# A gated recurrence on 8 cores: high parts of the products taken from early estimates of r and hh, with banks of their own

## The chip, the cores and the metric

One Trainium2 chip, all 8 cores, each with 16 of the 128 sequences; no core talks to another. The metric is device microseconds of the slowest core, the median of several runs.

## What is computed

A GRU-like recurrence over T = 64 steps with 256 features, and the input added at the end. Cut to what matters:

```
vz = cond @ C_z + b_z ;  vr = cond @ C_r + b_r ;  vh = cond @ C + b
xz, xr, xh = x @ W_z, x @ W_r, x @ W
for t in range(64):
    z  = sigmoid(xz[t] + h @ U_z + vz)
    r  = sigmoid(xr[t] + h @ U_r + vr)
    hh = tanh(xh[t] + (r * h) @ U + vh)
    h  = (1 - z) * h + z * hh
    y[t] = x[t] + h
```

All of it is float32 and has to come out near float32 accuracy.

## The kernel before

Features lie on the 128 partitions in two halves (`m` of the output, `k` of the input); a step's state is 128 x 32 (two halves of 16 sequences). To keep accuracy with fast matmuls, every factor is split in two parts: weights `u_hi`, `u_lo` and moving tensors such as `rh_hi` (float16, the rounded value) and `rh_lo` (float16, the exact value less `rh_hi`). A product needs three groups of four matmuls (2 halves x 2 halves): high weights by high part, low weights by high part, high weights by low part. Groups whose moving tensor lies in a zero-padded frame write 48 columns (L269, `times_u_framed`), the others 16 (L261, `times_u`).

The input products x @ W are made in chunks of 16 steps. Each gate and chunk has a PSUM bank (`pre`, two parities of three gates). ScalarE first seeds a bank with v (L402, 128x512), then 36 matmuls of 256 columns per chunk (L291, `project`) add the products for the next chunk; 2 or 3 of them are issued in each step of the loop as fillers (`FILLERS`). There are none in the last chunk, t = 48 to 63. The matmuls with U add on top of these sums.

A step t in the order written out for each engine:

- TensorE: waits for `rh_hi`, H by `rh_hi` (`u_hi`, `u_lo`), waits for `rh_lo`, H by `rh_lo` (L261), fillers; then for the next step's R gate: `s_hi`, `s_lo`, `q_hi`, then `u_lo` by `h_hi`, then `q_lo` (L261, its end releases r); then Z with `h_hi` and `h_lo` (12 matmuls), a filler. 44 matmuls with U in all.
- ScalarE: r (L438), z (L441), keep = 1 - z (L443), hh (L447), each as soon as its sums are in; seeds and the rounding of x (L394) stand behind hh.
- VectorE: `rh_hi` (L527), `rh` (L528), `rh_lo` (L530); `s_hi` (L549), `s` = keep*h (L550), `s_lo` (L552); `q_hi`, `q` = z*hh (L533, both); `h_hi` (L561), `q_lo` (L563), `h_new` (L566), `h_lo` (L568). 12 operations of 128x32; behind them in some steps the low part of x (L577) and, every fourth step, the output of four steps (L538, 128x128).

```
            dve.wait_ge(x_plus_s_ready, 1)
            dve.wait_ge(q_made, 2 * t + 1)
            result(y_sb[:, t], q[:], x_plus_s[:])
```

Of the kernel before, what the change touches and what calls it, by code (L numbers as in the profile page):

```python
# [31 lines left out]
P = 128  # L32
# [19 lines left out]
HI_HI, LO_HI, HI_LO = range(3)  # L52

# [6 lines left out]
def gated_recurrence(nc, x, small, u_all, w_all, c_all, out):  # L60
# [5 lines left out]
    with ExitStack() as ctx:  # L66
# [43 lines left out]
        keep = sb("keep", [P, NC, B])  # L110
        rh, rh_lo = sb("rh", [P, NC, B]), sb("rh_lo", [P, NC, B], F16)
        s, q, q_lo = sb("s", [P, NC, B]), sb("q", [P, NC, B]), sb("q_lo", [P, NC, B], F16)
        x_plus_s = sb("x_plus_s", [P, NC, B])

        FRAMED = ("rh_hi", "s_hi", "s_lo", "q_hi", "h_hi", "h_lo")
        frames = sb("frames", [P, len(FRAMED), NC, FRAME], F16)
        framed = {name: frames[:, i] for i, name in enumerate(FRAMED)}
        rh_hi, s_hi, s_lo, q_hi, h_hi, h_lo = (framed[name][:, :, EDGE:EDGE + B] for name in FRAMED)
# [7 lines left out]
        hh = hh_ps[:, 0:NC * B].rearrange("p (m b) -> p m b", m=NC)  # L126
        bound_ps = r_ps[:, 0:3]
# [8 lines left out]
        def sums_beside(t, g, m):  # L136

            bank = pre[t // CHUNK % 2][g][:].rearrange("p t m b -> p (t m b)")
            at = (t % CHUNK * NC + m) * B  # L140
            if at + B + EDGE <= CHUNK * NC * B:
                return bank[:, at:at + B + EDGE], slice(EDGE, FRAME)
            return bank[:, at - EDGE:at + B], slice(0, EDGE + B)
# [7 lines left out]
        def scale_of(what, g):  # L151
# [13 lines left out]
        banks_marked = sem("banks_marked")  # L165
        u_max_ready = sem("u_max_ready")
# [12 lines left out]
        seeded = [sem(f"seeded{g}") for g in range(3)]  # L179

# [3 lines left out]
        hh_summed = sem("hh_summed")  # L184
        r_ready = sem("r_ready")
        gates_ready = sem("gates_ready")
        hh_ready = sem("hh_ready")
        rh_made, rh_lo_ready = sem("rh_made"), sem("rh_lo_ready")
        s_made, s_lo_ready = sem("s_made"), sem("s_lo_ready")
        q_made, q_lo_ready = sem("q_made"), sem("q_lo_ready")  # L190
        h_made, h_lo_ready = sem("h_made"), sem("h_lo_ready")
# [13 lines left out]
        MARKED_LAST = 3 + R  # L205

        FILLERS = {}
        for c in range(1, CHUNKS):
            steps = range(max(1, (c - 1) * CHUNK), c * CHUNK)
# [46 lines left out]
        def _(pe):  # L256
# [15 lines left out]

            def project(c, products):

                mm = None
                for g, m, part, k in products:
                    weights, moving = ((w_hi, x_hi), (w_lo, x_hi), (w_hi, x_lo))[part]
                    if m == 0 and k == 0:
                        if part == HI_HI:

                            pe.wait_ge(seeded[g], c + 1)
                            if g == PART_GATES[part][0] or c == 0:
                                pe.wait_ge(x_hi_ready, c + 1)
# [4 lines left out]
                        elif part == HI_LO and (g == PART_GATES[part][0] or c == 0):  # L288

                            pe.wait_ge(x_lo_ready[c], 1 if c == 0 else CHUNK // GROUP)  # L290
                    mm = nc.tensor.matmul(chunk_sums(c, g, m), weights[:, g, k, m * P:(m + 1) * P],  # L291
                                          chunk_of(moving, c)[:, :, k],
                                          start=False, stop=False, skip_group_check=True)
                return mm
# [39 lines left out]

            for g, summed in ((Z, z_summed), (H, hh_summed)):
                project(0, FIRST_PRODUCTS[g]).then_inc(summed, 1)
            project(0, FIRST_PRODUCTS[R])

            for t in range(T - 1):
                todo, products = FILLERS.get(t, (0, []))  # L340
                if t:

                    pe.wait_ge(rh_made, 2 * (t - 1) + 1)
                    times_u_framed(t, H, u_hi, "rh_hi")
                    times_u_framed(t, H, u_lo, "rh_hi")
                    pe.wait_ge(rh_lo_ready, t)
                    times_u(t, H, u_hi, rh_lo, last=True).then_inc(hh_summed, 1)
                    project(todo, products[:-1])

                    pe.wait_ge(s_made, 2 * (t - 1) + 1)  # L350
                    times_u_framed(t + 1, R, u_hi, "s_hi")
                    pe.wait_ge(s_lo_ready, t)
                    times_u_framed(t + 1, R, u_hi, "s_lo")
                else:

                    pe.wait_ge(u_hi_ready[R], 1)
                    pe.wait_ge(u_lo_ready[R], 1)

                pe.wait_ge(q_made, 2 * t + 1)  # L360
                times_u_framed(t + 1, R, u_hi, "q_hi")
                if t:
                    pe.wait_ge(h_made, 2 * (t - 1) + 1)
                high = "h_hi" if t else "q_hi"
                times_u_framed(t + 1, R, u_lo, high)
                pe.wait_ge(q_lo_ready, t + 1)
                times_u(t + 1, R, u_hi, q_lo, last=True).then_inc(r_summed, 1)
                if t == 0:

                    for g in (Z, H):  # L370
                        pe.wait_ge(u_hi_ready[g], 1)
                        pe.wait_ge(u_lo_ready[g], 1)

                times_u_framed(t + 1, Z, u_hi, high)
                times_u_framed(t + 1, Z, u_lo, high)
                if t:
                    pe.wait_ge(h_lo_ready, t)
# [257 lines left out]
```

## Time and profile before

| | |
|---|---|
| median of 3 runs | 163.9 us (162.89 to 163.95) |
| the profiled execution | 163.94 us |
| its span, slowest core (6) | 162.1 us (the cores: 158.4 to 162.1) |
| PE (matmul) busy | 153.1 us, 94% of the span |
| PEld (weight load) busy | 125.2 us, 77% |
| DVE (VectorE) busy | 122.5 us, 76% |
| ACT (ScalarE) busy | 52.8 us, 33% |

The span is the time from the first to the last instruction of one core; some 1.8 us of the execution lie around it. Matmuls overlap in the pipeline and the end of each is modelled, so a PE busy of 94% doesn't mean an array that is full. In the rows below a merged row stands for several instructions of one kind: its start is the first one's.

### The profile page before, as it was taken

The page shows a single profiled execution, that of the slowest core. Times are in us where ns is not written, and L with a number is a line of the kernel's source. Part 1 is how long each engine was busy: PE and PEld are TensorE (multiplying, and loading weights), DVE is VectorE, ACT ScalarE, POOL GpSimd, SP SyncE. Part 2 cuts the span into 40 slices and gives each one's busy share as a digit, 9 for nine tenths or more (in the row PEclk, how much of TensorE's full clock was granted, in tenths as well). Part 3 has the DMA queues.
Part 4 walks back from the last instruction along what each step waited for, and adds up shares of the span by engine and source line. Part 5 has one row for each costly group of instructions (what it writes and reads, how often), then busy time and mean ns, then how long its engine had stood idle before and what let it go on. Part 6 is the DMA issues. An engine that isn't in the chain of part 4 may idle for free.

```text
span 162.1 us, 7052 instructions; the slowest of 8 cores (158.4 to 162.1 us)
## 1 busy us (share of the span) xinstructions
PE 153.1 (94%) x2951; PEld 125.2 (77%) x2951; DVE 122.5 (76%) x804; ACT 52.8 (33%) x274; POOL 3.9 (2%) x7
## 2 busy tenths in 40 slices
PE   8496999999999999999999999999999899999993
PEld 2385998888788787878787878787887688888883
DVE  0453548888787888888788888887888788787874
ACT  3015245322333553223334542233323223322231
POOL 2006000000000000000000000000000000000000
PEclk9955589999999999999999999999999955555555
DMA  5789000000000010000000100000000100000100
GB/s 146 195 156 341 8 4 2 4 6 0 4 6 0 9 64 0 4 6 0 4 4 0 71 4 2 4 4 4 2 4 4 65 4 0 6 4 0 53 0 20
DMA packets 2911, 4.92 MB, mean 30 GB/s; under 512 B 704, under 2 KB 832, under 8 KB 2880
## 3 DMA queue, kind: packets, MB, share of 16 engines
q1 hardware_dynamic: 2880, 4.48, 9.9%
q8 instruction: 23, 0.38, 1.0%
q14 instruction: 8, 0.07, 0.1%
HBM read 3.43 MB, written 1.05 MB: 28 GB/s over the span
## 4 chain that ended last, share of the span: by engine, by line
PE 87%; DMA 6%; DVE 2%; SPq 2%; issue 1%; ACT 1%; DVEq 0%
PE pre L269 57%; PE pre L291 17%; PE pre L261 10%; DMA c_raw<-c 6%; PE r_ps L308 1%; SPq L225 1%; SPq L228 1%; PE pre L300 1%; DVE frames L527 0%; ACT r_ps L438 0%; DVE frames L552 0%; DVE rh_lo L530 0%; SPq L229 0%; SPq L226 0%; DVE frames L549 0%
## 5 line engine op out<-in xcount | busy, mean ns | idle before, releaser
L269 PE MATMUL pre<-frames,u_hi 128*128 128x48 f16 x1500 | 93.6, 192 | 1.9 <-DVE frames L527 0.5
L269 PEld LDWEIGHTS pre<-frames,u_hi 128*128 128x128 f16 x1500 | 63.5, 100 | 20.1 <-DVE frames L527 1.8
L269 PE MATMUL pre<-frames,u_lo 128*128 128x48 f16 x756 | 52.5, 190 | 0.0
L269 PEld LDWEIGHTS pre<-frames,u_lo 128*128 128x128 f16 x756 | 34.3, 100 | 3.1
L438 ACT ACTIVATE r_ps<-pre 128x32 f32<-128x32 f32 x63 | 11.5, 182 | 52.3 <-PE pre L261 52.3
L447 ACT ACTIVATE hh_ps<-pre 128x32 f32<-128x32 f32 x64 | 11.6, 182 | 29.2 <-PE pre L261 26.9
L527 DVE TENSOR_TENSOR frames<-r_ps,h_all 128x32 f16<-128x32 f32 x63 | 12.0, 191 | 10.7 <-ACT r_ps L438 9.3
L533 DVE SCALAR_TENSOR_TENSOR frames<-z,hh_ps 128x32 f16<-128x32 f32 x63 | 11.8, 188 | 8.9 <-ACT hh_ps L447 3.1
L441 ACT ACTIVATE z<-pre 128x32 f32<-128x32 f32 x64 | 12.6, 197 | 13.7 <-PE pre L269 11.8
L261 PE MATMUL pre<-rh_lo,u_hi 128*128 128x16 f16 x252 | 16.5, 174 | 0.0
L261 PE MATMUL pre<-q_lo,u_hi 128*128 128x16 f16 x256 | 16.0, 171 | 0.0
L291 PE MATMUL pre<-x_lo,w_hi 128*128 128x256 f32 x48 | 15.0, 361 | 0.0
L291 PE MATMUL pre<-x_hi,w_lo 128*128 128x256 f32 x48 | 14.9, 359 | 0.0
L291 PE MATMUL pre<-x_hi,w_hi 128*128 128x256 f32 x48 | 14.8, 365 | 0.0
L530 DVE TENSOR_TENSOR rh_lo<-rh,frames 128x32 f16<-128x32 f32 x63 | 12.1, 192 | 2.2
L552 DVE TENSOR_TENSOR frames<-s,frames 128x32 f16<-128x32 f32 x62 | 11.9, 192 | 2.1
L568 DVE TENSOR_TENSOR frames<-h_all,frames 128x32 f16<-128x32 f32 x62 | 11.9, 192 | 2.1
L261 PEld LDWEIGHTS pre<-rh_lo,u_hi 128*128 128x128 f16 x252 | 10.7, 99 | 2.9
L549 DVE TENSOR_TENSOR frames<-keep,h_all 128x32 f16<-128x32 f32 x62 | 11.9, 192 | 1.0
L443 ACT ACTIVATE keep<-pre 128x32 f32<-128x32 f32 x63 | 12.1, 192 | 0.0
L561 DVE TENSOR_TENSOR frames<-s,frames 128x32 f16<-128x32 f32 x62 | 11.9, 192 | 0.0
L550 DVE TENSOR_TENSOR s<-keep,h_all 128x32 f32<-128x32 f32 x62 | 11.4, 184 | 0.0
(49 smaller groups left out, 139.2 us busy)
## 6 DMA issues: line engine op xcount, KB each, us to landing
x_sb<-x_t SPq DMA_DIRECT2D x4, 256.0 KB, 7.9
u_raw<-u SPq DMA_DIRECT2D x3, 256.0 KB, 3.8
c_raw<-c SPq DMA_DIRECT2D x3, 256.0 KB, 5.9
w_raw<-w SPq DMA_DIRECT2D x3, 256.0 KB, 9.7
out<-y_sb SPq DMA_DIRECT2D x3, 256.0 KB, 2.1
out<-y_sb SPq DMA_DIRECT2D x1, 192.0 KB, 1.9
out<-y_sb SPq DMA_DIRECT2D x1, 48.0 KB, 1.6
small_sb<-small SPq DMA_DIRECT2D x1, 19.0 KB, 5.2
```

The source lines that it names most:

```text
L261: mm = nc.tensor.matmul(sums(t, g)[:, m], weights[:, g, k, m * P:(m + 1) * P], moving[:, k], start=False, stop=last and k == NC - 1, skip_ ...
L269: mm = nc.tensor.matmul(out_wide, weights[:, g, k, m * P:(m + 1) * P], framed[name][:, k, part], start=False, stop=False, skip_group_check ...
L291: mm = nc.tensor.matmul(chunk_sums(c, g, m), weights[:, g, k, m * P:(m + 1) * P], chunk_of(moving, c)[:, :, k], start=False, stop=False, s ...
L441: nc.scalar.activation(z[:], sums(t, Z), ACT.Sigmoid, scale=back_z).then_inc(gates_ready, 1)
L443: nc.scalar.activation(keep[:], sums(t, Z), ACT.Sigmoid, scale=minus_back_z).then_inc(gates_ready, 1)
L527: nc.vector.tensor_tensor(rh_hi[:], r, h_all[:, t - 1], ALU.mult).then_inc(rh_made, 1)
L530: nc.vector.tensor_tensor(rh_lo[:], rh[:], rh_hi[:], ALU.subtract).then_inc(rh_lo_ready, 1)
L533: nc.vector.scalar_tensor_tensor(out=place, in0=z[:], scalar=STATE, in1=hh, op0=ALU.mult, op1=ALU.mult).then_inc(q_made, 1)
L549: nc.vector.tensor_tensor(s_hi[:], keep[:], h_old, ALU.mult).then_inc(s_made, 1)
L552: nc.vector.tensor_tensor(s_lo[:], s[:], s_hi[:], ALU.subtract).then_inc(s_lo_ready, 1)
L561: nc.vector.tensor_tensor(h_hi[:], s[:], q_hi[:], ALU.add).then_inc(h_made, 1)
L568: nc.vector.tensor_tensor(h_lo[:], h_new, h_hi[:], ALU.subtract).then_inc(h_lo_ready, 1)
```

## The change

It makes high parts early, from estimates:

- A second half of the banks `r_ps` and `hh_ps` (columns 256 to 511) holds guess sums for 8 steps. ScalarE copies the projected sums into it, four steps at a time (`seed_guess`, 128x128). TensorE adds one group of four matmuls, `u_hi` by the high part only (`times_u_guess`). From these sums ScalarE makes `hh_guess` and `r_guess`.
- `h_hi` becomes s + z*hh_guess, made before the exact hh is there; `h_lo` = q - (h_hi - s), so that the two add up to the exact state. `rh_hi` becomes r_guess * h; `rh_lo` = r*h - rh_hi, with the exact r.
- The parts of s and q go, and with them their framed matmuls. R and Z now take `h_hi` with `u_hi` and `u_lo`, then `h_lo`.
- The fillers sit around `rh_lo`'s matmuls, and for t > 48 one matmul of zeros, 512 columns wide, stands there into a bank that nothing reads any more. Seeds move to steps 0, 1 and 3 of a chunk, the rounding of x to step 13.
- keep is made ahead of z. One further matmul of zeros, 256 columns, marks each guess half in the preamble.

```diff
+        def guess_sums(t, g, n=1):
+            at = t % (2 * GROUP) * NC * B
+            return guess_half[g][:, at:at + n * NC * B]
...
+            def times_u_guess(t, g, name):
+                for k in range(NC):
+                    for m in range(NC):
+                        out_wide, part = guess_beside(t, g, m)
+                        mm = nc.tensor.matmul(out_wide, u_hi[:, g, k, m * P:(m + 1) * P], framed[name][:, k, part],
+                                              start=False, stop=False, skip_group_check=True)
+                return mm
...
+            for t in range(1, T - 1):
                 todo, products = FILLERS.get(t, (0, []))
...
+                pe.wait_ge(rh_hi_ready, t)
+                pe.wait_ge(guess_seeded[H], min(1 + (t + 1) // GROUP, T // GROUP))
+                times_u_guess(t, H, "rh_hi").then_inc(hh_guess_summed, 1)
+                times_u_framed(t, H, u_hi, "rh_hi")
+                times_u_framed(t, H, u_lo, "rh_hi")
+                project(todo, products[:2])
+                pe.wait_ge(rh_lo_ready, t)
+                times_u(t, H, u_hi, rh_lo, last=True).then_inc(hh_summed, 1)
+                project(todo, products[2:])
+                if t > T - CHUNK:
+
+                    zeros(FREE_LAST)
+
+                pe.wait_ge(h_hi_ready, t + 1)
+                pe.wait_ge(guess_seeded[R], min(1 + (t + 2) // GROUP, T // GROUP))
+                times_u_guess(t + 1, R, "h_hi").then_inc(r_guess_summed, 1)
+                times_u_framed(t + 1, R, u_hi, "h_hi")
+                times_u_framed(t + 1, R, u_lo, "h_hi")
+                times_u_framed(t + 1, Z, u_hi, "h_hi")
+                times_u_framed(t + 1, Z, u_lo, "h_hi")
+                pe.wait_ge(h_lo_ready, t + 1)
+                times_u(t + 1, R, u_hi, h_lo, last=True).then_inc(r_summed, 1)
+                times_u_framed(t + 1, Z, u_hi, "h_lo").then_inc(z_summed, 1)
...
                 act.wait_ge(z_summed, t + 1)
-                nc.scalar.activation(z[:], sums(t, Z), ACT.Sigmoid, scale=back_z).then_inc(gates_ready, 1)
                 if t:
+                    nc.scalar.activation(keep[:], sums(t, Z), ACT.Sigmoid, scale=minus_back_z).then_inc(keep_ready, 1)
+                nc.scalar.activation(z[:], sums(t, Z), ACT.Sigmoid, scale=back_z).then_inc(z_ready, 1)
+
+                if 0 < t < T - 1:
+                    act.wait_ge(hh_guess_summed, t)
+                    nc.scalar.activation(hh_guess[:].rearrange("p m b -> p (m b)"), guess_sums(t, H), ACT.Tanh, scale=back_h).then_inc(hh_guess_ready, 1)
+
+                if t == 1 or t % GROUP == GROUP - 2 and t + GROUP < T:
+
+                    act.wait_ge(rh_ready, t)
...
                 act.wait_ge(hh_summed, t + 1)
                 nc.scalar.activation(hh, sums(t, H), ACT.Tanh, scale=back_h).then_inc(hh_ready, 1)
 
+                if t == 0 or t % GROUP == GROUP - 2 and t + GROUP < T:
+
+                    act.wait_ge(q_ready, t + 1)
+                    seed_guess((t + GROUP - 1) // GROUP, H)
...
+                if at in SEED_STEPS and c + 1 < CHUNKS:
+                    seed(c + 1, SEED_STEPS[at])
+
+                if 0 < t < T - 1:
+                    act.wait_ge(r_guess_summed, t)
+                    nc.scalar.activation(r_guess[:].rearrange("p m b -> p (m b)"), guess_sums(t + 1, R), ACT.Sigmoid,
+                                         scale=back_r).then_inc(r_guess_ready, 1)
...
+            def rh_low(t):
 
                 dve.wait_ge(r_ready, t)
-                nc.vector.tensor_tensor(rh_hi[:], r, h_all[:, t - 1], ALU.mult).then_inc(rh_made, 1)
-                nc.vector.tensor_tensor(rh[:], r, h_all[:, t - 1], ALU.mult).then_inc(rh_made, 1)
-                dve.wait_ge(rh_made, 2 * t)
+                nc.vector.tensor_tensor(rh[:], r, h_all[:, t - 1], ALU.mult).then_inc(rh_ready, 1)
+                dve.wait_ge(rh_hi_ready, t)
+                dve.wait_ge(rh_ready, t)
                 nc.vector.tensor_tensor(rh_lo[:], rh[:], rh_hi[:], ALU.subtract).then_inc(rh_lo_ready, 1)
...
+                rh_low(t)
+
+                dve.wait_ge(keep_ready, t)
+                nc.vector.tensor_tensor(s[:], keep[:], h_old, ALU.mult).then_inc(s_ready, 1)
+                dve.wait_ge(z_ready, t + 1)
+                dve.wait_ge(hh_guess_ready, t)
+                z_times(q_guess[:], hh_guess[:]).then_inc(q_guess_ready, 1)
+                dve.wait_ge(s_ready, t)
+                dve.wait_ge(q_guess_ready, t)
+                nc.vector.tensor_tensor(h_hi[:], s[:], q_guess[:], ALU.add).then_inc(h_hi_ready, 1)
+                dve.wait_ge(h_hi_ready, t + 1)
+                nc.vector.tensor_tensor(hi_less_s[:], h_hi[:], s[:], ALU.subtract).then_inc(hi_less_s_ready, 1)
+
                 dve.wait_ge(hh_ready, t + 1)
...
+                z_times(q[:], hh).then_inc(q_ready, 1)
+                dve.wait_ge(hi_less_s_ready, t)
+                dve.wait_ge(q_ready, t + 1)
+                nc.vector.tensor_tensor(h_lo[:], q[:], hi_less_s[:], ALU.subtract).then_inc(h_lo_ready, 1)
+                nc.vector.tensor_tensor(h_new, s[:], q[:], ALU.add).then_inc(h_ready, 1)
+
+                dve.wait_ge(h_ready, t)
+                dve.wait_ge(r_guess_ready, t)
+                nc.vector.tensor_tensor(rh_hi[:], r_guess[:], h_new, ALU.mult).then_inc(rh_hi_ready, 1)
```

The last step keeps its shape; it now has two waits ahead of `q` (`z_ready`, then `hh_ready`) and two ahead of the output.

## Rows read from the trace of the kernel before

**Rows 1.** The page, busy time of each engine (us, share, instructions)
```profile
PE 153.1 (94%) x2951; PEld 125.2 (77%) x2951; DVE 122.5 (76%) x804; ACT 52.8 (33%) x274; POOL 3.9 (2%) x7
```
**Rows 2.** The waits: us in total, times, longest
```profile
ACT r_ps L438 <- PE pre L261: 52.3, 63, 1.0
```
**Rows 3.** Timeline of step t = 28: start us, us, engine, line, what
```profile
81.78 0.19 DVE L527 TENSOR_TENSOR frames<-r_ps,h_all 128x32 f16<-128x32 f32 x1
81.89 0.18 DVE L528 TENSOR_TENSOR rh<-r_ps,h_all 128x32 f32<-128x32 f32 x1
...
82.11 0.19 DVE L530 TENSOR_TENSOR rh_lo<-rh,frames 128x32 f16<-128x32 f32 x1
...
82.36 0.26 PE L261 MATMUL pre<-rh_lo,u_hi 128*128 128x16 f16 x4
...
82.47 0.49 PE L291 MATMUL pre<-x_lo,w_hi 128*128 128x256 f32 x2
...
82.65 0.18 ACT L447 ACTIVATE hh_ps<-pre 128x32 f32<-128x32 f32 x1 [0.46 <-PE pre L261]
...
82.80 0.58 PE L269 MATMUL pre<-frames,u_hi 128*128 128x48 f16 x12
82.86 0.19 DVE L533 SCALAR_TENSOR_TENSOR frames<-z,hh_ps 128x32 f16<-128x32 f32 x1
...
83.09 0.19 DVE L561 TENSOR_TENSOR frames<-s,frames 128x32 f16<-128x32 f32 x1
...
83.45 0.25 PE L261 MATMUL pre<-q_lo,u_hi 128*128 128x16 f16 x4
...
83.65 0.26 PE L269 MATMUL pre<-frames,u_lo 128*128 128x48 f16 x4
83.73 0.18 ACT L438 ACTIVATE r_ps<-pre 128x32 f32<-128x32 f32 x1 [0.90 <-PE pre L261]
83.76 0.27 PE L269 MATMUL pre<-frames,u_hi 128*128 128x48 f16 x4
...
83.94 0.19 DVE L527 TENSOR_TENSOR frames<-r_ps,h_all 128x32 f16<-128x32 f32 x1 [0.24 <-ACT r_ps L438]
```
**Rows 4.** Timeline, the same operation of VectorE at t = 1, 53 and 63
```profile
23.39 0.19 DVE L527 TENSOR_TENSOR frames<-r_ps,h_all 128x32 f16<-128x32 f32 x1 [0.49 <-ACT r_ps L438]
...
136.12 0.19 DVE L527 TENSOR_TENSOR frames<-r_ps,h_all 128x32 f16<-128x32 f32 x1 [0.31 <-ACT r_ps L438]
...
158.65 0.19 DVE L527 TENSOR_TENSOR frames<-r_ps,h_all 128x32 f16<-128x32 f32 x1
```
**Rows 5.** Windows: us, busy of PE, PEld, DVE, ACT, POOL; PEclk, DMA share, GB/s
```profile
30.00:125.00 95.00, 93.94 (x2037) 76.45 (x2036) 79.03 (x549) 32.58 (x184) 0.00 (x0) 1.00 0.03 9
133.00:158.00 25.00, 24.93 (x492) 21.08 (x490) 20.11 (x138) 7.14 (x44) 0.00 (x0) 0.50 0.03 10
```
**Rows 6.** Timeline, framed matmuls of TensorE in that second window
```profile
138.12 0.34 PE L269 MATMUL pre<-frames,u_lo 128*128 128x48 f16 x4
...
138.28 0.68 PE L269 MATMUL pre<-frames,u_hi 128*128 128x48 f16 x8
```
**Rows 7.** Timeline at t = 0: hh and q_hi, with a wait by itself between
```profile
21.43 0.18 ACT L447 ACTIVATE hh_ps<-pre 128x32 f32<-128x32 f32 x1 [2.27 <-PE pre L291]
...
21.72 0.19 DVE L533 SCALAR_TENSOR_TENSOR frames<-z,hh_ps 128x32 f16<-128x32 f32 x1 [3.11 <-ACT hh_ps L447]
```
**Rows 8.** Timeline at t = 63: q and the output, with a wait by itself between
```profile
159.75 0.19 DVE L533 SCALAR_TENSOR_TENSOR q<-z,hh_ps 128x32 f32<-128x32 f32 x1
160.04 0.19 DVE L538 SCALAR_TENSOR_TENSOR y_sb<-q,x_plus_s 128x32 f32<-128x32 f32 x1
```
**Rows 9.** Those waits on VectorE's queue, L556 and L597: duration ns, start us
```profile
L556 DVEq EVENT_SEMAPHORE  x1: 21/21/21, 21.6 to 21.6; - x1
...
L597 DVEq EVENT_SEMAPHORE  x1: 21/21/21, 160.0 to 160.0; - x1
```
**Rows 10.** Groups by shape: a seed of 512 columns (busy us, mean ns)
```profile
L402 ACT COPY pre<-v 128x512 f32<-128x512 f32 x12 | 7.0, 584 | 0.0
```

More of the change, by code:

```diff
@@ L110, in gated_recurrence @@
         keep = sb("keep", [P, NC, B])
+        r_guess, hh_guess = sb("r_guess", [P, NC, B]), sb("hh_guess", [P, NC, B])
         rh, rh_lo = sb("rh", [P, NC, B]), sb("rh_lo", [P, NC, B], F16)
-        s, q, q_lo = sb("s", [P, NC, B]), sb("q", [P, NC, B]), sb("q_lo", [P, NC, B], F16)
+        s, q, q_guess = sb("s", [P, NC, B]), sb("q", [P, NC, B]), sb("q_guess", [P, NC, B])
+        hi_less_s = sb("hi_less_s", [P, NC, B])
         x_plus_s = sb("x_plus_s", [P, NC, B])
-        FRAMED = ("rh_hi", "s_hi", "s_lo", "q_hi", "h_hi", "h_lo")
+        FRAMED = ("rh_hi", "h_hi", "h_lo")
         frames = sb("frames", [P, len(FRAMED), NC, FRAME], F16)
         framed = {name: frames[:, i] for i, name in enumerate(FRAMED)}
-        rh_hi, s_hi, s_lo, q_hi, h_hi, h_lo = (framed[name][:, :, EDGE:EDGE + B] for name in FRAMED)
+        rh_hi, h_hi, h_lo = (framed[name][:, :, EDGE:EDGE + B] for name in FRAMED)
         pre = [[pb(f"pre{parity}{g}", [P, CHUNK, NC, B]) for g in range(3)] for parity in range(2)]
@@ L339, in _ @@
-            for t in range(T - 1):
-                todo, products = FILLERS.get(t, (0, []))
[L341 to L377, printed above, removed]
-                    times_u_framed(t + 1, Z, u_hi, "h_lo").then_inc(z_summed, 1)
-                else:
-                    times_u(t + 1, Z, u_hi, q_lo, last=True).then_inc(z_summed, 1)
-                project(todo, products[-1:])
@@ L383, in _ @@
-            pe.wait_ge(rh_made, 2 * (T - 2) + 1)
+            project(0, FIRST_PRODUCTS[R]).then_inc(projected[R], 1)
+            mark_guesses(R)
+            pe.wait_ge(u_hi_ready[R], 1)
+            pe.wait_ge(u_lo_ready[R], 1)
+            pe.wait_ge(h_hi_ready, 1)
+            times_u_framed(1, R, u_hi, "h_hi")
+            times_u_framed(1, R, u_lo, "h_hi")
+            pe.wait_ge(h_lo_ready, 1)
+            times_u(1, R, u_hi, h_lo, last=True).then_inc(r_summed, 1)
+            for g in (Z, H):
+                pe.wait_ge(u_hi_ready[g], 1)
+                pe.wait_ge(u_lo_ready[g], 1)
@@ L399, in seed @@
                 if read > 0:
-                    ready, count = ((r_ready, read - 1), (gates_ready, 2 * read - 1), (hh_ready, read))[g]
+                    ready, count = ((r_ready, read - 1), (z_ready, read), (hh_ready, read))[g]
                     act.wait_ge(ready, count)
```

139 lines of the change are left out of this document (81 added, 58 removed).

## Prediction

> **What bounds the kernel now.** I read the page first. PE is busy for 94% of the span, DVE for 76%, ACT for 33% [rows 1]; but the ends of matmuls are modelled and they overlap, so 94% isn't yet a bound. The waits say more: ScalarE waits 63 times for the last matmuls ahead of r, 52.3 us in all [rows 2]. It is a loop of dependences through three engines. One step of the timeline shows it [rows 3]: rh_hi 81.78, rh .11 behind it in VectorE's queue, rh_lo .22 after rh (it needs rh), TensorE's matmuls on rh_lo .25 later, hh .29 later, q_hi .21, h_hi .23, the q_lo matmuls at 83.45, r .28 later, rh_hi again at 83.94: 2.16 us. TensorE has room: a group of four framed matmuls takes .11 (83.65 to 83.76), so the 44 with U cost some 1.2 us, and 2 or 3 fillers at most .33 for two (82.47 to 82.80).
>
> The step's length is steady: t = 1 to 28 is 23.39 to 81.78, 27 steps of 2.163; t = 53 to 63 is 136.12 to 158.65, ten steps of 2.253 [rows 3, 4]. The windows say why they differ: the granted clock is 1.00 (2.4 GHz) while there are fillers and .50 (1.2 GHz) near the end, after they have run out [rows 5]. The 62 steps between take 158.65 - 23.39 = 135.26 us.
>
> **The new loop.** Each link is taken from a row of its own kind. VectorE to TensorE .25, four matmuls after a wait to ScalarE .29, ScalarE to VectorE .21, VectorE to a VectorE operation that needs it .22, one behind the other in its queue .11 [rows 3].
>
> The exact values still go round once a step: q, h_lo, TensorE, r, rh, rh_lo, TensorE, hh, q. That is .22 + .25 + .29 + .21 + .22 + .25 + .29 + .21 = 1.94. What it saves against 2.16 is the queueing of rh behind rh_hi and of h_hi and q_lo behind q_hi.
>
> But the change writes two waits ahead of many VectorE operations, and the second, the one that stands by itself, is each time the one that ends last: rh_ready ahead of rh_lo, hh_guess_ready ahead of q_guess, q_guess_ready ahead of h_hi, q_ready ahead of h_lo. The kernel before has this case twice. At t = 0 q_hi starts .29 after hh (21.43, 21.72) [rows 7], where step 28 has .21 (82.65, 82.86) [rows 3]: +.08. At t = 63 the output starts .29 after q [rows 8], where rh_lo is .22 after rh [rows 3]: +.07. The wait itself is recorded at 21.6 and at 160.0, between producer and user, and takes 21 ns [rows 9]; the instruction behind it follows only then. So a link through such a wait is .28 to .29 and not .22 or .21. (The Trainium skill, Perfetto Trace Analysis, Identifying Dependency Chains, says that an instruction waiting on several engines may get EventSemaphore instructions ahead of it; the two rows agree.) With .28 for a user behind a queued producer and .29 behind one that started after a pause, the exact loop is .28 + .25 + .29 + .21 + .29 + .25 + .29 + .21 = 2.07.
>
> VectorE's own order is longer still. After rh_lo stand s (.11), q_guess (.11; hh_guess has been there), h_hi (.28, it needs q_guess through such a wait), hi_less_s (.22, it needs h_hi), and only then q (.11). From q to the next q: .28 + .25 + .29 + .21 + .29 to rh_lo = 1.32, + .11 + .11 + .28 + .22 + .11 = 2.15. hh is ready for q at 2.07, so the queue decides by .08. This is my step: **2.15 us**, against 2.163 in the fast part and 2.253 in the slow one.
>
> The other loads fit beside it, times from q: h_new .28 + .11 = .39, rh_hi .22 later at .61, TensorE .86, hh_guess 1.15, and + .29 is 1.44; q_guess can't start before 1.32 + .22 = 1.54 anyway (slack .10). TensorE from .86: 12 matmuls .33, two fillers at most .33, that is 1.52; rh_lo's matmuls are due at 1.32 + .25 = 1.57. h_hi is at 2.15 - .33 = 1.82, its matmuls from 2.07, 20 of them .55, to 2.62; h_lo's are due at 2.15 + .53 = 2.68. Little slack, but some. The 44 matmuls with U stay 44: the two guess groups replace s_lo and q_hi, in effect.
>
> ScalarE has two activations more, .1 each, in idle time. r_guess is due by .61 - .29 = .32 after q and could be at -.08 + .29 = .21. In steps 0, 1 and 3 of a chunk a seed stands ahead of it; it lasts .58 [rows 10] and starts about .17 ahead of q, so r_guess slips to .3 or .4, up to .1 late, which the slack of .10 at q_guess takes. The 15 or so copies of H's sums wait for q: r_guess at about .4, as late. Their bounds: nothing to .1 each, 0 to 2 us in all; I take 0. The two operations of 128x128 (output, low part of x) start behind rh_hi at .72 and have until rh, 1.03.
>
> **The last chunk's clock.** The 512 columns of zeros take the place of 2.25 fillers of 256 columns. With fillers the granted clock was 1.00 over 95 us; without it was .50 [rows 5]. I take it that it stays 1.00, and the last chunk goes at 2.15 too.
>
> **The ends.** In the preamble TensorE is busy right through, so the two marks of 256 columns count: between .1 and .3 each (a filler of that width costs at most .17 at the full clock [rows 3], twice that at half), together .3. The first copy of guess sums stands ahead of r at t = 1: 0 to .2, taken as .1. At t = 63 q now has a wait by itself: +.08 [rows 7].
>
> **Sum.** 62 steps of 2.15 are 133.3, against 135.26: -2.0, of which the last chunk's clock gives some 1.4. With +.3, +.1 and +.1: -1.5. The profiled execution took 163.94 us, equal to the median 163.9: **162.4 us**. An error of .02 in the step is 1.2 us, so the case's own range is 160.8 to 164.4.
>
> **The rivals.**
> - *The waits cost nothing.* In favour: the two places where I see the cost lie outside the steady loop. Against: both show it, .07 and .08, and the wait's own record lies between. The step is then 1.94: VectorE's order gives .22 + .25 + .29 + .21 + .22 + .11 + .11 + .22 + .22 + .11 = 1.96, so 1.95. 62 x 1.95 = 120.9, -14.4 + .5: **150.0 us**. This is also what the Trainium skill would have (VectorE: DVE Perf Modes, The DRAIN you can't avoid): semaphores between operations cost nothing extra, only the number of operations counts, and that falls from 12 to 10 a step. Rows 7 and 8 speak against it.
> - *The clock falls all the same in the last chunk*, and the kernel comes out slower. Place: the 20 matmuls between h_hi and h_lo. At half clock four framed matmuls take .16 (138.12, 138.28) [rows 6], 20 take .80 instead of .55, so h_lo's start .72 after q and not .53. That is +.19 a step: 2.34; the zeros at half speed may push h_hi's too, to 2.43. Decides from where the clock is .50: 13 steps x .19 to .28 = +2.5 to +3.6 on 162.4: **165.4 us**. In favour: matmuls of zeros stand where fillers stood, but aren't the same work. Against: they are as wide in sum as the fillers that held it.
> - *ScalarE's copies and seeds are on the path*: .1 to .2 in 25 steps, **165.0 us** at the upper end, 164 in the middle. Against: the slack above.
> - *The change doesn't do what it says*: h_hi isn't early, because q_guess stands behind rh_lo. That is half true in my own sum: h_hi starts .33 ahead of q, not a matmul group's wait ahead.
>
> **How the numbers follow.** Chances: my case .68, free waits .15, clock .10, copies .07. A measurement of this kernel tells about 1% from no change, so faster means under 162.3 and slower over 165.5. My case lies astride the first bound: .32 of its .68 faster, .34 the same, .02 slower. Free waits add .15 to faster; the clock .04 to the same and .06 to slower; copies .03 and .04. Sum: faster .47, same .41, slower .12. The range leaves out the free waits and half of the slow ends, and its low end allows for waits that cost .05 and not .07, four of them on the path (2.07 a step, 62 x .08 = 5.0 less): 157.5 to 165.2.
>
> **What the changed profile would show.** Right: VectorE's rh_lo starts .28 to .29 after rh, h_hi .28 after q_guess, h_lo .28 after q; q directly behind hi_less_s, without a pause; a distance of 2.15 from one r to the next, the same at t = 28 and t = 58; PEclk 1.00 to the end. ScalarE waits for the last r matmuls as long as before. Wrong: .22 in those places and steps near 1.95 (first rival); PEclk .5 after about 130 us and steps over 2.3 there (second); r_guess behind a copy with rh_hi over .7 after q (third). If q starts .21 after hh with VectorE idle ahead of it, my order of the two loops was wrong and the exact loop sets the step.

## The result, and the profile after

The kernel after takes **165.56 us** (median of 4 runs, 165.18 to 165.95), the kernel before beside it 163.61 us (4 runs, 162.89 to 163.95). The ratio is 1.0126, 95% interval 1.008 to 1.0171: slower by 1.3%, where 162.4 and a range up to 165.2 had been forecast. The profiled execution took 165.44 us, its slowest core (7) has a span of 163.7 us, and the eight cores lie between 159.9 and 163.7.

The page of the kernel after: the shares of the engines, and the granted clock in 40 slices.

```profile
PE 142.1 (87%) x2967; PEld 113.2 (69%) x2967; DVE 112.7 (69%) x680; ACT 75.3 (46%) x430; POOL 3.5 (2%) x7
...
PEclk9855599999999999999999999999999879999999
...
q8 instruction: 23, 0.38, 0.8%
q14 instruction: 12, 0.10, 0.2%
```

PE and DVE are less busy than in [rows 1] and ACT more, and the kernel is longer, so it is still a loop of dependences that sets the time. The clock now holds to the end, but for a dip in slices 32 and 33. The last two lines, of the page's list of DMA queues (packets, MB), become important below; the page of before has 23 and 8 there, not 23 and 12.

The waits, grouped by who waited for what (us in all, times, longest us):

```profile
ACT r_ps L495 <- PE pre L289: 22.6, 62, 0.6
...
ACT r_guess L530 <- PE r_ps L305: 12.7, 37, 0.5
```

ScalarE waited 52.3 us ahead of r before [rows 2]; it is 22.6 now, mostly since r_guess, with its own wait of 12.7, stands in that gap. That I had it "as long as before" was wrong, and costs nothing.

One step of the timeline (t = 28, core 7), where before's stands in [rows 3]:

```profile
83.04 0.18 ACT L495 ACTIVATE r_ps<-pre 128x32 f32<-128x32 f32 x1 [0.57 <-PE pre L289]
...
83.25 0.19 DVE L600 TENSOR_TENSOR rh<-r_ps,h_all 128x32 f32<-128x32 f32 x1
...
83.55 0.19 DVE L603 TENSOR_TENSOR rh_lo<-rh,frames 128x32 f16<-128x32 f32 x1
...
83.66 0.18 DVE L634 TENSOR_TENSOR s<-keep,h_all 128x32 f32<-128x32 f32 x1
83.76 0.18 DVE L606 SCALAR_TENSOR_TENSOR q_guess<-z,hh_guess 128x32 f32<-128x32 f32 x1
...
84.05 0.19 DVE L640 TENSOR_TENSOR frames<-s,q_guess 128x32 f16<-128x32 f32 x1
84.09 0.18 ACT L515 ACTIVATE hh_ps<-pre 128x32 f32<-128x32 f32 x1 [0.51 <-PE pre L289]
84.28 0.19 DVE L642 TENSOR_TENSOR hi_less_s<-frames,s 128x32 f32<-128x32 f16 x1
...
84.38 0.18 DVE L606 SCALAR_TENSOR_TENSOR q<-z,hh_ps 128x32 f32<-128x32 f32 x1
...
84.67 0.19 DVE L648 TENSOR_TENSOR frames<-q,hi_less_s 128x32 f16<-128x32 f32 x1
...
84.92 0.26 PE L289 MATMUL pre<-frames,u_hi 128*128 128x16 f16 x4
...
85.21 0.18 ACT L495 ACTIVATE r_ps<-pre 128x32 f32<-128x32 f32 x1 [0.41 <-PE pre L289]
```

Read it from q (84.38): h_lo .29 later, its matmuls .25, r .29, and in the step above rh .21 after r, rh_lo .30 after rh, s .11, q_guess .10, h_hi .29, hi_less_s .23, and q directly behind it at .10, although hh has been there since 84.09 (+ .21 = 84.30). These are the ten links of the forecast in its order, and VectorE's queue decides over the exact loop by .08, as forecast. From r to r it is 2.17 us, not 2.15. The three places in which a wait stands by itself ahead of an operation are the .30, the .29 and the .29.

The timeline again, ahead of that step (t = 27), where the step, which ends with the 83.04 above, is not 2.17 but 2.34:

```profile
80.70 0.18 ACT L495 ACTIVATE r_ps<-pre 128x32 f32<-128x32 f32 x1 [0.25 <-PE pre L289]
...
81.71 0.19 DVE L640 TENSOR_TENSOR frames<-s,q_guess 128x32 f16<-128x32 f32 x1
...
82.10 0.19 DVE L642 TENSOR_TENSOR hi_less_s<-frames,s 128x32 f32<-128x32 f16 x1 [0.20 <-DVE frames L640]
```

hi_less_s stands .39 behind h_hi and not .23: VectorE paused in the middle of a dependent pair, with nothing of another engine to wait for. Seven steps of the 62 have such a pause, those after r(3), r(11), r(19), r(27), r(36), r(52) and r(61); against 2.174 they are longer by .284, .055, .288, .164, .213, .098 and .210, together 1.3 us.

Windows of core 7, around the end (us, busy of PE, PEld, DVE, ACT, POOL; PEclk, DMA share, GB/s); [rows 5] has before's:

```profile
130.00:133.20 3.20, 3.06 (x63) 2.50 (x62) 2.22 (x15) 1.58 (x10) 0.00 (x0) 0.50 0.02 5
133.50:160.00 26.50, 23.02 (x547) 16.70 (x543) 19.41 (x124) 11.84 (x77) 0.00 (x0) 1.00 0.03 11
```

The granted clock is 1.00 (2.4 GHz) in the last chunk, where before it was .50 (1.2 GHz), but for some 3 us near its start, in t = 49 and 50, where it is .50. The two steps in that stretch take 128.88 to 131.26 and 131.26 to 133.61, 2.37 and 2.35:

```profile
128.88 0.18 ACT L495 ACTIVATE r_ps<-pre 128x32 f32<-128x32 f32 x1 [0.40 <-PE pre L289]
...
131.26 0.18 ACT L495 ACTIVATE r_ps<-pre 128x32 f32<-128x32 f32 x1 [0.54 <-PE pre L289]
...
133.61 0.18 ACT L495 ACTIVATE r_ps<-pre 128x32 f32<-128x32 f32 x1 [0.43 <-PE pre L289]
```

And the first step, which is 2.53 long (23.22 to 25.75):

```profile
23.22 0.18 ACT L495 ACTIVATE r_ps<-pre 128x32 f32<-128x32 f32 x1
...
23.43 0.19 DVE L628 TENSOR_TENSOR frames<-r_ps,h_all 128x32 f16<-128x32 f32 x1 [0.53 <-ACT r_ps L495]
...
24.29 0.19 DVE L606 SCALAR_TENSOR_TENSOR q_guess<-z,hh_guess 128x32 f32<-128x32 f32 x1 [0.17 <-ACT hh_guess L504]
...
25.75 0.18 ACT L495 ACTIVATE r_ps<-pre 128x32 f32<-128x32 f32 x1 [0.33 <-PE pre L289]
```

There is no guess for r(1), so rh_hi(1) waits for the exact r, and hh_guess and q_guess behind it: q_guess comes 1.07 after r and not .72.

The whole account from r(1) to r(63): forecast 133.3, measured 136.77, in the kernel before 135.26.

| term | us |
|---|---|
| forecast, 62 x 2.15 | 133.3 |
| regular step 2.173 and not 2.15, 62 x .023 | +1.4 |
| seven pauses of VectorE | +1.3 |
| first step 2.53 and not 2.17 | +.36 |
| two steps at half clock, core 7 | +.37 |
| measured | 136.8 |

What lies ahead of r(1) grew by .05 (r starts at 23.22; before at 23.17, with rh_hi behind it at the 23.39 of [rows 4]) and what lies behind r(63) by .03, where I had put +.5 together. The .05 compares the slowest core of each kernel; over all cores r(1) starts between 19.5 and 23.2 us in the kernel before and between 19.8 and 23.2 in the kernel after, so the price of the marks and of the first copy can't be read from it. 162.4 + 3.5 - .4 is the 165.5 of the profiled execution.

### The profile page after: what moved, and what is told of

Its sections match the earlier page's. It is cut to its first block, busy times and chain, and to the rows that moved or that the text cites. A ratio compares the mean times of both kernels' runs of the same rounds, so it can differ in the third digit from the quotient of the medians.

```text
span 163.7 us, 7561 instructions; the slowest of 8 cores (159.9 to 163.7 us)
## 1 busy us (share of the span) xinstructions
PE 142.1 (87%) x2967; PEld 113.2 (69%) x2967; DVE 112.7 (69%) x680; ACT 75.3 (46%) x430; POOL 3.5 (2%) x7
## 4 chain that ended last, share of the span: by engine, by line
PE 51%; DVE 24%; issue 9%; ACT 7%; DMA 6%; SPq 2%; DVEq 1%
PE pre L297 17%; PE pre L289 11%; PE r_ps L305 9%; PE pre L327 8%; DMA c_raw<-c 6%; DVE rh L600 6%; ACT r_ps L495 5%; DVE frames L640 4%; DVE rh_lo L603 4%; DVE q_guess L606 3%; DVE s L634 3%; PE hh_ps L305 2%; PE pre L338 2%; PE r_ps L346 1%; SPq L253 1%
## 5 line engine op out<-in xcount | busy, mean ns | idle before, releaser
L297 PE MATMUL pre<-frames,u_hi 128*128 128x48 f16 x1008 | 61.9, 184 | 0.0
L297 PEld LDWEIGHTS pre<-frames,u_hi 128*128 128x128 f16 x1008 | 43.6, 96 | 0.1
L515 ACT ACTIVATE hh_ps<-pre 128x32 f32<-128x32 f32 x64 | 11.6, 182 | 30.4 <-PE pre L289 28.5
L305 PE MATMUL r_ps<-frames,u_hi 128*128 128x48 f16 x248 | 17.0, 187 | 8.4 <-DVE frames L640 7.8
L495 ACT ACTIVATE r_ps<-pre 128x32 f32<-128x32 f32 x63 | 11.5, 182 | 22.6 <-PE pre L289 22.6
L530 ACT ACTIVATE r_guess<-r_ps 128x32 f32<-128x32 f32 x62 | 12.4, 200 | 12.8 <-PE r_ps L305 12.7
L305 PE MATMUL hh_ps<-frames,u_hi 128*128 128x48 f16 x248 | 16.9, 187 | 1.3 <-DVE frames L653 0.8
L600 DVE TENSOR_TENSOR rh<-r_ps,h_all 128x32 f32<-128x32 f32 x63 | 12.1, 191 | 8.3 <-ACT r_ps L495 7.4
L640 DVE TENSOR_TENSOR frames<-s,q_guess 128x32 f16<-128x32 f32 x62 | 11.9, 192 | 6.6 <-DVE q_guess L606 0.2
L648 DVE TENSOR_TENSOR frames<-q,hi_less_s 128x32 f16<-128x32 f32 x62 | 11.9, 192 | 6.5
L289 PE MATMUL pre<-frames,u_hi 128*128 128x16 f16 x252 | 16.2, 173 | 0.1
L653 DVE TENSOR_TENSOR frames<-r_guess,h_all 128x32 f16<-128x32 f32 x62 | 11.9, 192 | 3.1
```

Source lines behind the costliest of these rows:

```text
L289: mm = nc.tensor.matmul(sums(t, g)[:, m], weights[:, g, k, m * P:(m + 1) * P], moving[:, k], start=False, stop=last and k == NC - 1, skip_ ...
L297: mm = nc.tensor.matmul(out_wide, weights[:, g, k, m * P:(m + 1) * P], framed[name][:, k, part], start=False, stop=False, skip_group_check ...
L305: mm = nc.tensor.matmul(out_wide, u_hi[:, g, k, m * P:(m + 1) * P], framed[name][:, k, part], start=False, stop=False, skip_group_check=True)
L495: nc.scalar.activation(r, sums(t, R), ACT.Sigmoid, scale=back_r).then_inc(r_ready, 1)
L530: nc.scalar.activation(r_guess[:].rearrange("p m b -> p (m b)"), guess_sums(t + 1, R), ACT.Sigmoid, scale=back_r).then_inc(r_guess_ready, 1)
L600: nc.vector.tensor_tensor(rh[:], r, h_all[:, t - 1], ALU.mult).then_inc(rh_ready, 1)
```

## The experiments

The theory: the late wait, written second and so standing by itself ahead of its instruction, costs .07 to .08 us a link, and takes back what the shorter loop gives. Its rivals: VectorE's extra operations and order alone make the step (then a swap of waits changes nothing); the added load on ScalarE does; the clock does. The rows of after can't part these, since every step of after has all of them.

### The late wait first, in all places

```diff
-                dve.wait_ge(rh_hi_ready, t)
                 dve.wait_ge(rh_ready, t)
+                dve.wait_ge(rh_hi_ready, t)
                 nc.vector.tensor_tensor(rh_lo[:], rh[:], rh_hi[:], ALU.subtract)
```

The same swap ahead of q_guess (hh_guess_ready first, z_ready behind it), of h_hi (q_guess_ready, then s_ready), of h_lo (q_ready, then hi_less_s_ready), and of the last step's q and output. The waits themselves, their number and all instructions stay.

> The changed kernel with the two waits ahead of rh_lo, q_guess, h_hi, h_lo (and of q and the output in the last step) written in the other order, so that the late one is carried by the instruction and the early one stands by itself; instruction count and work unchanged. Late waits cost (my theory): each of the four links falls from .29 to .22, the step from 2.17 to about 1.95, 62 steps give -13.8 us: 151 to 152 us, 0.93 of the kernel before. Rival, an additional queue instruction costs the same wherever it stands: no change, 165.6 us, step 2.17. Rival, TensorE's or ScalarE's added work sets the step: no change either. For the pauses of about .28 us seen every 128 instructions of VectorE: if they show only because the queue behind a late wait is empty, most of them shrink here; if they come with the instruction count alone, they stay at the same instructions and the same size.

Measured: **154.55 us** (154.32 to 155.43), ratio to before .9469 [.9446, .9492], so 11.0 us less than after and 8.6 less than before. The timeline (core 2), in a step in which ScalarE has a seed and one without:

```profile
62.16 0.59 ACT L445 COPY pre<-v 128x512 f32<-128x512 f32 x1
...
62.67 0.20 ACT L530 ACTIVATE r_guess<-r_ps 128x32 f32<-128x32 f32 x1
...
63.06 0.18 ACT L495 ACTIVATE r_ps<-pre 128x32 f32<-128x32 f32 x1 [0.18 <-PE pre L289]
...
63.28 0.18 DVE L600 TENSOR_TENSOR rh<-r_ps,h_all 128x32 f32<-128x32 f32 x1
...
63.50 0.19 DVE L603 TENSOR_TENSOR rh_lo<-rh,frames 128x32 f16<-128x32 f32 x1
...
64.39 0.19 DVE L606 SCALAR_TENSOR_TENSOR q<-z,hh_ps 128x32 f32<-128x32 f32 x1
...
64.61 0.19 DVE L648 TENSOR_TENSOR frames<-q,hi_less_s 128x32 f16<-128x32 f32 x1
...
65.15 0.18 ACT L495 ACTIVATE r_ps<-pre 128x32 f32<-128x32 f32 x1 [0.41 <-PE pre L289]
...
67.12 0.18 ACT L495 ACTIVATE r_ps<-pre 128x32 f32<-128x32 f32 x1 [0.34 <-PE pre L289]
```

rh_lo is .22 after rh and h_lo .22 after q: the .07 is gone from each. The regular step (65.15 to 67.12) is 1.97, by finer reading 1.965, which is the 1.96 that the prediction's first rival worked out for waits that cost nothing. So VectorE's order was rightly summed, and the place of the waits is worth .21 a step; the rival that order and operations alone make the step falls. The result misses 151 to 152 because a second limit comes up: where a copy or a seed stands ahead of r_guess on ScalarE (62.16, r_guess after it), rh_hi slips and the step takes 2.09 (63.06 to 65.15). Of the 62 steps 25 have one: 22 are longer by .13, and the three of the last chunk, which have no fillers, by .07; together 3.1 us. That is the third rival of the prediction, hidden in the kernel after, where such steps take the regular 2.17 though rh_hi is .07 late in those with a copy, and seen only when the waits are cheap. The pauses of VectorE shrink too: at the places of the kernel after they now sum to some .5 us and not 1.3, so .8 of the gain is theirs.

### The late wait first, at rh_lo alone

The edit above and nothing else.

> The changed kernel with only the two waits ahead of rh_lo swapped. Late waits cost: rh to rh_lo falls from .296 to .22, the step by .075, 62 steps give -4.6 us: 161 us, below the kernel before (0.984). Rivals (instruction count, TensorE or ScalarE set the step): no change, 165.6 us.

Measured: 162.05 us (160.98 to 162.58, 7 runs), ratio to before .9913 [.9884, .9942]; 3.5 us less than after, where 4.6 was expected from .074 x 62. The regular step is 2.104, so .069 less, and that is the price of one such wait. But every fourth step stays at 2.171. The timeline (core 6) around one of them, from 88.62 to 90.80:

```profile
88.01 0.25 ACT L459 COPY hh_ps<-pre 128x128 f32<-128x128 f32 x1 [0.32 <-DVE q L606]
...
88.17 0.20 ACT L530 ACTIVATE r_guess<-r_ps 128x32 f32<-128x32 f32 x1
...
88.48 0.19 DVE L653 TENSOR_TENSOR frames<-r_guess,h_all 128x32 f16<-128x32 f32 x1
...
88.62 0.18 ACT L495 ACTIVATE r_ps<-pre 128x32 f32<-128x32 f32 x1 [0.25 <-PE pre L289]
...
89.34 0.19 DVE L606 SCALAR_TENSOR_TENSOR q_guess<-z,hh_guess 128x32 f32<-128x32 f32 x1
...
90.69 0.28 DVE L611 SCALAR_TENSOR_TENSOR y_sb<-h_all,x_sb 128x128 f32<-128x128 f32 x1
...
90.80 0.18 ACT L495 ACTIVATE r_ps<-pre 128x32 f32<-128x32 f32 x1 [0.41 <-PE pre L289]
```

They are the steps behind a copy of H's sums on ScalarE (88.01): r_guess stands behind the copy, rh_hi comes .14 ahead of r and not .22, and q_guess .72 after r and not .65. All 15 such steps are long. The output's operation on VectorE stands at the end of the same steps (90.69), but it is over ahead of the next rh, which follows r by the regular .21, and the steps that begin behind it are regular. So the third rival is on the path here too; 15 x .067 is 1.0, nearly the missing 1.1.

### A late wait put into the kernel before, and an early one

The kernel before has one wait ahead of rh_lo. Each of these two adds one more, on frames_ready, which was satisfied long ago; the only difference is where it is written.

```diff
+                dve.wait_ge(frames_ready, 1)
                 dve.wait_ge(rh_made, 2 * t)
                 nc.vector.tensor_tensor(rh_lo[:], rh[:], rh_hi[:], ALU.subtract)
```

> The kernel before with one more wait ahead of rh_lo, on a semaphore that was satisfied long ago, written first, so that the late wait on rh stands by itself. Late waits cost: rh to rh_lo goes from .215 to .29, the step from 2.163 to 2.24, +4.6 us: 168.2 us; pauses of VectorE's stream may show too, up to 1 us more. Rival, waits by themselves cost nothing: 163.6 us.

```diff
                 dve.wait_ge(rh_made, 2 * t)
+                dve.wait_ge(frames_ready, 1)
                 nc.vector.tensor_tensor(rh_lo[:], rh[:], rh_hi[:], ALU.subtract)
```

> The same pair of waits in the other order: the satisfied one stands by itself, the late one is carried. Same number of instructions as the run with the late wait. Late waits cost: no change to the kernel before, 163.6 us, rh to rh_lo .215. Rival, an additional queue instruction costs wherever it stands: 168 us as in the other order.

Measured: the first **167.95 us** (167.24 to 168.19), ratio 1.028 [1.025, 1.0311]; the second 163.35 (163.06 to 163.88), ratio 1.0012 [.9993, 1.0031]. The same two operations in the timelines, with the late wait by itself:

```profile
81.53 0.18 DVE L528 TENSOR_TENSOR rh<-r_ps,h_all 128x32 f32<-128x32 f32 x1
81.82 0.19 DVE L531 TENSOR_TENSOR rh_lo<-rh,frames 128x32 f16<-128x32 f32 x1
```

and with the early one by itself:

```profile
81.25 0.18 DVE L528 TENSOR_TENSOR rh<-r_ps,h_all 128x32 f32<-128x32 f32 x1
81.46 0.19 DVE L531 TENSOR_TENSOR rh_lo<-rh,frames 128x32 f16<-128x32 f32 x1
```

.29 against .21. Sixty-three late waits cost 4.8 us (by the interval 4.1 to 5.1): 63 x .07 is 4.4, and a single step lengthened by a pause of VectorE (2.366) gives .05. The late wait's own record starts .22 after rh, where rh_lo itself starts when it carries the wait, and rh_lo follows .07 later. Sixty-three satisfied ones cost nothing that can be measured. The step goes from 2.163 to 2.234, at half clock from 2.253 to 2.320. This is the cleanest of the runs, since everything else is the kernel before: not that there is one more wait matters, but which one ends last.

### Without the zeros

```diff
-                if t > T - CHUNK:
-                    zeros(FREE_LAST)
```

The matmuls of zeros are left out; they add nothing to any sum.

> The changed kernel without the matmuls of zeros in t = 49 to 62. If they hold the clock: it falls to .50 at about 128 to 132 us, 20 matmuls take .80, h_lo's start late, the step is about 2.37 in the last 12 or so steps, +2.3 us: 168 us. If the fillers before were enough or the zeros do nothing: clock and time as in the changed kernel, 165.6 us.

Measured: 168.11 us (167.34 to 168.81), ratio 1.0247 [1.0221, 1.0272], 2.5 more than after (2.0 by the two ratios). The granted clock is .50 from about 131 us to the end. The last chunk's timeline (core 0):

```profile
141.18 0.19 DVE L644 TENSOR_TENSOR frames<-q,hi_less_s 128x32 f16<-128x32 f32 x1
...
141.61 0.27 PE L289 MATMUL pre<-frames,u_hi 128*128 128x16 f16 x4
...
141.91 0.18 ACT L491 ACTIVATE r_ps<-pre 128x32 f32<-128x32 f32 x1 [0.54 <-PE pre L289]
```

At this clock h_lo's matmuls start .43 after h_lo and not .25: the framed matmuls behind h_hi are not done in time. The step is 2.37 (139.55 to 141.91), as the second rival worked out for its lower case (2.34). So the zeros do what the prediction took them to do, and they are worth 13 x .19 = 2.5 us; the change without them would have been slower by 2.5%.

### Where VectorE pauses: twelve instructions more at the head

The pauses of the kernel after stand at instructions 60, 188, 316 or 317, 444, 572, 828 or 829 and 956 of VectorE's stream: 128 apart, waits counted. The edge between them, at 700, shows no pause. If the place in the stream is the cause, 12 instructions more at its head must move each pause 12 instructions earlier in the program; if an operation, a step or a DMA of the kernel is, they stay.

```diff
+            for i in range(12):
+                nc.vector.memset(spare[:, i:i + 1], 0.0)
```

> The changed kernel with 12 memsets of one column at the head of VectorE's stream, while it waits for the first load anyway. If the pauses sit at every 128th instruction of VectorE's stream, they move 12 instructions earlier in the program: the long steps after r(2), r(19), r(27), r(36) and r(61) go, and new ones stand at t = 10 (s, about .29), t = 18 (.17), t = 26 (.28), t = 43 (.29) and t = 51 (.28), with small ones (.05) at t = 2, 35 and 60; the sum stays near 1.4 us, 165.6 us. Rival, they belong to steps (output stores, seeds, a data load) or to the time: the long steps stay where they are.

Measured (one run): 165.63 us. The long steps are now those after r(2), r(10), r(18), r(26), r(35), r(43) (2.215, 2.494, 2.338, 2.526, 2.235, 2.462), and those after r(3), r(11), r(19), r(27), r(36) and r(61) are regular. Of the two more that were forecast, after r(51) (.28) and near r(60) (.05), nothing is seen. In core 7 a dip of the clock ends just ahead of r(51), but the six cores without a dip have a regular step there as well. The pair of t = 27 from above, for instance:

```profile
82.23 0.19 DVE L644 TENSOR_TENSOR frames<-s,q_guess 128x32 f16<-128x32 f32 x1
82.45 0.19 DVE L646 TENSOR_TENSOR hi_less_s<-frames,s 128x32 f32<-128x32 f16 x1
```

(The Trainium skill, Runtime: NRT & Kernel Launch, Instruction fetch mechanics, has refills in blocks of 16 KiB, 256 instructions, and their cost mostly hidden. The 23 packets of the other instruction queue have that size, and 23 x 256 = 5888 is close to TensorE's 5934 matmuls and weight loads. On VectorE the distance is 128 and the step shows up to .29 of it; there the measurement decides.)

### Toward a better version

Three runs went after the second limit that the first swap had laid open, each built on the one before. The first moves ScalarE's r_guess ahead of the copies, seeds and x_hi of its step, and swaps the waits of rh_hi too (zeros also at t = 48):

```diff
+                if 0 < t < T - 1:
+                    act.wait_ge(r_guess_summed, t)
+                    nc.scalar.activation(r_guess[:].rearrange("p m b -> p (m b)"), guess_sums(t + 1, R), ...
...
-                dve.wait_ge(h_ready, t)
                 dve.wait_ge(r_guess_ready, t)
+                dve.wait_ge(h_ready, t)
                 nc.vector.tensor_tensor(rh_hi[:], r_guess[:], h_new, ALU.mult)
```

> The run with all late waits carried, and ScalarE's copies of H's sums, seeds and rounding of x moved from behind hh to behind r_guess; ahead of rh_hi the waits swapped too; the matmul of zeros also at t = 48. My theory: the steps of 2.09 to 2.10 that the swapped kernel still has (26 or so of 62, +.13 each, 3.4 us in all) come from r_guess standing behind a copy or a seed on ScalarE; they fall to 1.96, r(1) to r(63) goes from 125.6 to about 123 us, 152 us in all (0.93 of the kernel before). Rival: those steps come from fillers or from TensorE; then they stay, 154.5 us. Seeds of .58 us now stand ahead of the next r and may cost .06 in 11 steps.

Measured: 154.17 us (153.05 to 155.04), ratio .9409 [.9373, .9445], beside its own before of 163.76. Steps with fillers are at 2.02 to 2.03, others at 1.963. The expectation of 152 missed, and the timeline shows why:

```profile
41.58 0.18 DVE L649 TENSOR_TENSOR h_all<-s,q 128x32 f32<-128x32 f32 x1
...
41.87 0.19 DVE L653 TENSOR_TENSOR frames<-r_guess,h_all 128x32 f16<-128x32 f32 x1
```

rh_hi starts .29 after h_new: with r_guess early, h_ready is the wait that ends last, and I had put it second. TensorE's twelve matmuls and two fillers behind rh_hi then end late, and rh_lo's matmuls start .75 after r and not .69.

The second shares semaphores between neighbours, so that one wait covers two producers and VectorE's stream falls to 751 instructions:

```diff
-                nc.vector.tensor_tensor(s[:], keep[:], h_old, ALU.mult).then_inc(s_ready, 1)
-                dve.wait_ge(hh_guess_ready, t)
-                dve.wait_ge(z_ready, t + 1)
-                z_times(q_guess[:], hh_guess[:]).then_inc(q_guess_ready, 1)
-                dve.wait_ge(q_guess_ready, t)
-                dve.wait_ge(s_ready, t)
+                nc.vector.tensor_tensor(s[:], keep[:], h_old, ALU.mult).then_inc(sg_made, 1)
+                dve.wait_ge(z_made, 2 * t + 1)
+                z_times(q_guess[:], hh_guess[:]).then_inc(sg_made, 1)
+                dve.wait_ge(sg_made, 2 * t)
```

> The same with shared semaphores: rh_hi and rh count on one, s and q_guess on one, hi_less_s and q on one, z and hh_guess on one, so that VectorE's queue has four waits by themselves fewer in each step (some 750 instructions, not 1000). If a satisfied wait by itself costs nothing, the regular step stays 1.96 and only the number of pauses (one in 128 instructions) falls from 8 to 6: 0 to 0.5 us less than the run before it. Rival: each wait by itself costs a little wherever it stands; then the regular step falls by .02 or more for each, 1 us and more in all.

Measured: 153.93 us (152.52 to 154.62), ratio .9404 [.9382, .9425]: no difference from the one before that the intervals show. The steps are the same 2.02 and 1.966; 249 instructions of waiting fewer are worth nothing measurable in the step, since the waits that ended last were carried already. The pauses fall further than forecast: one of the six edges shows one (the step after r(48), 2.198), where the run before it had six long steps, and r(1) to r(63) takes 125.2 and not 125.9 in the profiled executions.

The third puts h_ready first at rh_hi again:

```diff
-                dve.wait_ge(r_guess_ready, t)
                 dve.wait_ge(h_ready, t)
+                dve.wait_ge(r_guess_ready, t)
                 nc.vector.tensor_tensor(rh_hi[:], r_guess[:], h_new, ALU.mult)
```

> The kernel with shared semaphores, with the two waits ahead of rh_hi back in the first order (h_ready, the late one, carried; r_guess_ready by itself). In the two runs before it rh_hi started .29 after h_new and not .22, TensorE's 12 matmuls and two fillers then ended behind rh_lo, and the step with fillers was 2.02. My theory: the step is 1.96 with fillers too, 46 steps less .06 are 2.7 us: 151 us, 0.925 of the kernel before. Rival: the 2.02 comes from the copies and seeds at their new place; then nothing changes, 153.9 us.

Measured: **151.96 us** (151.64 to 152.25), ratio .9286 [.9261, .931], the fastest of all. The same pair:

```profile
60.53 0.18 DVE L643 TENSOR_TENSOR h_all<-s,q 128x32 f32<-128x32 f32 x1
...
60.75 0.19 DVE L647 TENSOR_TENSOR frames<-r_guess,h_all 128x32 f16<-128x32 f32 x1
```

.22 again, and 1.963 to 1.967 from r to r in steps with fillers too. One swap of two lines is worth 2.0 us. Some steps with a seed or with the rounding of x are still at 2.03 to 2.04.

## Why the prediction was wrong

It forecast a gain of 1.5 us and there was a loss of 2.0. The step of the prediction that failed is its term for r(1) to r(63), the **62 steps of 2.15**, 133.3 us, on which the whole margin rested; it measured 136.8. Of the 3.5 us between, 1.4 are a mis-sized step, and 2.0 are what the term had at nothing: VectorE's pauses, the first step and a dip of the clock.

- *The loop and its order: right.* VectorE's queue sets the step, q stands directly behind hi_less_s, and the exact loop is .08 shorter. The run with all waits swapped came to the 1.96 that the same sum gives.
- *The price of a late wait by itself: right, .07 to .08.* It rested on two rows outside the steady loop; the two runs that add a wait to the kernel before measured it alone, .071 in the step for the late wait and nothing for the early one. In each of those two rows both waits are for one engine (ScalarE at t = 0, VectorE itself at t = 63), so here it is the second semaphore that brings the wait by itself, and not a second engine.
- *The size of the step: 2.15, measured 2.173.* Ten links were taken to two digits from rows of two digits. By finer reading they are .283, .250, .295, .214, .296, .109, .102, .289, .226 and .110, together 2.174: rh_lo's link is .296 and not .29, h_hi's .289 and not .28, hi_less_s's .226 and not .22. No link was off by more than .01. Times 62 it is 1.4 us, and a step that I had as .013 shorter than before's fast 2.163 is .010 longer. I had written that .02 in the step is 1.2 us, and then drew most of the range on the faster side.
- *VectorE's pauses: left out, +1.3.* Before's steps show none (27 of them are 2.163 in the mean), though its stream crosses six edges of 128 instructions, so the rows that I had did not hold this term. The kernel after crosses eight and shows seven; why they show there is open.
- *The first step: left out, +.36.* I summed the steady loop for 62 steps; the first has no guess of r.
- *The clock: right in the last chunk, with a hole.* But for that dip it stayed at 1.00 and took some 1.0 us off, 13 x (2.253 - 2.173), where I had put 1.4; that the zeros hold it is confirmed by the run without them. Core 7 lost .37 in the dip.
- *The ends: .4 too dear, by luck in part.* Between the two slowest cores the ends differ by .08 and not .5, and this hides .4 of the other errors. The last q's share is .03; the rest depends on where r(1) happens to start in the core that is slowest.
- *Copies and seeds: rightly hidden*, in this kernel. They come out as soon as the step falls: .07 behind a copy with rh_lo's late wait gone, .13 with all of them gone.
- *The rivals.* "The waits cost nothing" is refuted by the runs that add and swap them. What the Trainium skill measured (VectorE: DVE Perf Modes, The DRAIN you can't avoid), eight operations taking the same time with and without a semaphore after each, does not carry over to a wait that stands by itself and ends last. The third rival's sum was wrong: .1 to .2 in 25 steps is 2.5 to 5 us, so its 165.0 is the lower end and not the upper. "The clock falls" happened only in the dip, though its time of 165.4 is nearly the one measured; it would have been right by accident.

Slower had been given .12. With the step at 2.15 +- .02 and nothing allowed for what the steady loop doesn't show, that was too little: the case's own upper end of 164.4 left room for the rounding alone.

## What to carry to other kernels

Where an instruction waits for two producers, write first the wait that will end last, or give both producers one semaphore: a late wait that stands by itself costs .07 us each time it is on the path, and writing four such pairs the other way round took 11 us off 165 here. All of this was measured on VectorE, with tiles of 128x32. If a forecast is a small difference of two long loops, take the links unrounded, multiply only then, and sum the first and last turns of the loop by themselves. A rewrite that makes the loop shorter lays the next limit open, so look again at the trace for which wait ends last: it was r_guess, and then h_ready.

## What had not been expected of the hardware

- VectorE can pause at an edge of 128 instructions of its stream; a step shows .06 to .29 us of it, and 12 instructions more at its head move it. Seven of eight edges show in the kernel after, none of six in the kernel before, one of six in the run with shared semaphores.
- The granted clock falls from 1.00 to .50 for some 3 us in three of the eight cores of the kernel after: core 7 at about 130 to 133 us, cores 1 and 5 at some stretch between 54 and 60 and again between 126 and 131 us. These stretches lie just behind t = 16 and t = 48, steps that have no fillers, and t = 48 has no zeros either. But t = 32 is such a step too and shows none, and the runs with all waits swapped and with rh_lo's alone have no zeros at t = 48 and no dip. What makes it is open. It costs .4 us in core 7; in cores 1 and 5, with two dips each, r(1) to r(63) takes 137.2 and 137.3 us against 136.4 in cores without one.
- A satisfied wait that stands by itself costs nothing measurable, though the profile records it with the same 21 ns as a late one: in the kernel before with an early wait added, L530, 63 times.
